# Attention kernel: the division by the softmax sums on GpSimd, and GpSimd's long operations in two halves

## The chip, the cores and the metric

The kernel runs on one core of a Trainium2 chip. The metric is the device time of one execution in microseconds (us). Five engines work side by side, each in its own program order: TensorE (PE, and PEld for its weight loads), VectorE (DVE), ScalarE (ACT), GpSimd (POOL) and SyncE (SP, which here only issues transfers). They wait for each other on semaphores.

## The reference, cut to what matters

One transformer layer over 32 images of 1025 tokens (1024 patches and a class token), width 64: an embedding with a state-space mixing stage, an attention stage, and a mixture of experts. The change touches the attention stage alone. There are 4 query heads of 16 columns and 2 key and value heads, and softmax is not approximated:

```
q, k = rope(h @ wq.T), rope(h @ wk.T);  v = h @ wv.T
scores = einsum('bhtd,bhsd->bhts', q, k) / sqrt(16)     # causal
att = softmax(where(causal, scores, -1e30))
y = einsum('bhts,bhsd->bhtd', att, v)
x = x + y @ wo.T
```

All matrices are computed as in the reference; the kernel sums exp(score - row maximum) * v first and divides by the sum of the exponentials afterwards. That division is what is moved.

## The kernel before

Three stages follow each other: mixing (to about 330 us), attention (about 330 to 1900 us) and the experts. Attention runs over 32 images m, two of which form a pair q.

**Per pair.** Operations on 128 x 1026 tiles (64 columns of each of two images in the partitions): ACT's affine, POOL's `add` (L1108), means and variances (PE, DVE), ACT's logarithms and roots in one burst (`logs`, `root`), POOL's `apply` twice (L1112), PE's `turn` and DVE's `turned`, and POOL's ten `split` steps (L1081 to L1097), which cut rotated queries and keys into three bf16 terms. All of POOL's operations named here have two inputs in SBUF and 1026 columns: 13 a pair.

**Per image.** A first pass finds row maxima: 41 times PE writes scores into one of two banks (`max`, L1453, L1456, L1448) and DVE takes the maximum from there (`take`, L1320, L1323, L1327). The maxima of an image become a shift (`shift` on DVE, `split_shift` on POOL, `shift_rows` on PE, `take_row` on ACT, `place` on SP). A second pass computes scores again (`score`, L1470), ACT takes the exponential (`exp`, L1165), POOL clears the upper triangle of diagonal blocks (`clear`, L1058), and PE sums probabilities times values (`values`, L1491). Passes of different images are interleaved: while image m is scored, the maxima of m + 1 are found.

**The end of a chunk.** The 1026 queries are done in three chunks of 384, 384 and 258. The value tiles carry a column of ones, so that the sums of the exponentials come out beside the products. `gather` (ACT, L1191) brings a chunk from PSUM to `unnormed`. `norm` (`normalize_chunk` on DVE) then turns it in blocks of 32 x 32 into `by_query` (L1342), takes the reciprocal of the sums (L1344), multiplies (L1346: both inputs, `by_query` and `den_recip`, lie in SBUF) and turns it back into `y` (L1351). `output` (PE, L1433) multiplies by the output weights, `residual` (DVE, L1359) adds to the image. There are 96 chunks, six a pair.

**What sets the order.** `attention_tasks` lists each task with an engine, a planned cost, a rank and what it must follow; `attention_plan` places at each step the task that can start earliest, the rank breaking ties. Each engine then runs its list in that order: nothing is rearranged at run time. A changed cost or a new task therefore moves rows on every engine.

Of the kernel before, what the change touches and what calls it, by code (L numbers as in the profile page):

```python
# [16 lines left out]
ALU = mybir.AluOpType  # L17
# [3 lines left out]
P = 128  # L21
# [6 lines left out]
TP = T + 1  # L28
# [3 lines left out]
NH, NKV, HD = 4, 2, 16  # L32
# [30 lines left out]
START = 8  # L63
# [581 lines left out]
HI, MID, LO = range(3)  # L645
# [23 lines left out]
Q_CHUNKS = ((0, 384), (384, 768), (768, TP))  # L669
# [34 lines left out]
VALUE_GROUPS = value_groups()  # L704


def attention_tasks(images):
# [20 lines left out]
    for q in range(images // 2):  # L728
        at = 2 * q - 4.3
# [21 lines left out]
                 {0: earlier("split", q, 1, 6), 6: ("split", q, 1)}.get(c))  # L751
        for step in range(10):
            r, x = divmod(step, 5)
            task("pool", ("split", q, step), 2.3, 2 * q - 1.9 + step / 10,
                 ("turned", q, (5, 8)[r]) if x == 0 else ("split", q, step - 1), ("split", q, step - 1) if step else None,
                 earlier("split", q, 1, 9), earlier("store_parts", q, 1, r) if x == 1 else None)
        for r in range(2):
# [2 lines left out]
    for m in range(images):  # L760
# [5 lines left out]
        for q in range(N_MAX):  # L766
            _, _, heads, _, n, _ = MAX_ITEMS[q]
# [12 lines left out]
        for t in range(N_SETS):  # L780
            c, j, _, n = SETS[t]
# [88 lines left out]
def attend(nc, chip, dram, images):  # L870
# [7 lines left out]
    with ExitStack() as ctx:  # L878
# [165 lines left out]
        def _(pool):  # L1044
# [15 lines left out]
            def split_shift(m):  # L1060
# [12 lines left out]
                pool.wait_ge(shift_steps, START + step + 4)  # L1073
                pool.tensor_tensor(sp3[:, LO, :], shift_rest[:, :], sp3[:, MID, :], ALU.subtract).then_inc(shift_steps, 1)

            def split_terms(q, r, x):
                held, step = (P, K_ROWS)[r], q * NSPLIT + 5 * r
                p3 = parts[r][0:held, :].rearrange("p (a n) -> p a n", a=3)
                if x == 0:
                    pool.wait_ge(shared_read, START + use_of["turn", q, (5, 8)[r]])  # L1080
                    pool.tensor_tensor(qk[0:held, :], by_cos[0:held, :], by_sin[0:held, :], ALU.add)\  # L1081
                        .then_inc(split_steps, 1)
                elif x == 1:
                    if q > 0:
                        pool.wait_ge(parts_stored, START + 32 * (q - 1) + 16 * (r + 1))
                    pool.tensor_tensor(p3[:, HI, :], by_cos[0:held, :], by_sin[0:held, :], ALU.add)\
                        .then_inc(split_steps, 1)
                elif x == 2:
                    pool.wait_ge(split_steps, START + step + 2)
                    pool.tensor_tensor(rest[0:held, :], qk[0:held, :], p3[:, HI, :], ALU.subtract)\  # L1090
                        .then_inc(split_steps, 1)
                elif x == 3:
                    pool.tensor_tensor(p3[:, MID, :], qk[0:held, :], p3[:, HI, :], ALU.subtract)\
                        .then_inc(split_steps, 1)
                else:
                    pool.wait_ge(split_steps, START + step + 4)
                    pool.tensor_tensor(p3[:, LO, :], rest[0:held, :], p3[:, MID, :], ALU.subtract)\  # L1097
                        .then_inc(split_steps, 1)

            nothing = pool.to_reg(0.0)  # L1100
            for kind, m, x in plan["pool"]:
                if kind == "clear":
                    clear_later(m, x)
                elif kind == "split_shift":
                    split_shift(m)
                elif kind == "add":
                    pool.wait_ge(affined, START + m + 1)
                    pool.tensor_tensor(pair_h[:, :], pair_h[:, :], pair_xc[:, :], ALU.add).then_inc(added, 1)  # L1108
                elif kind == "apply":
                    pool.wait_ge(rooted, START + 2 * m + x + 1)  # L1110
                    to = (pair_z, pair_hn[m % 2])[x]
                    pool.tensor_tensor(to[:, :], pair_xc[:, :], to[:, :], ALU.mult).then_inc(applied, 1)  # L1112
                elif kind == "split":
                    split_terms(m, *divmod(x, 5))

# [96 lines left out]
        def _(dve):  # L1212
# [123 lines left out]
            def normalize_chunk(m, c):  # L1336

                n, w = 3 * m + c, -(-(Q_CHUNKS[c][1] - Q_CHUNKS[c][0]) // 32) * 32
                cells = by_query[:, 0:w].rearrange("p (b r) -> p b r", r=32)
                ratio = den_recip[:, 0:w // 32]  # L1340
# [3 lines left out]
                dve.reciprocal(ratio, by_query[:, HD:w:32]).then_inc(inverted, 1)  # L1344
                dve.wait_ge(inverted, START + n + 1)
# [16 lines left out]
            for kind, m, x in plan["dve"]:  # L1362
                if kind == "turned":
                    take_turn(m, x)
                elif kind == "take":
                    take_max(m, x)
                elif kind == "shift":
                    take_shift(m)
                elif kind == "norm":
                    normalize_chunk(m, x)  # L1370
# [798 lines left out]
```

## Time and profile before

| | us |
|---|---|
| three timed runs, median | 3291.74 (3290.32 to 3297.04) |
| the profiled execution, its own time | 3295.1 |
| its span, first to last instruction | 3293.4 |
| PE busy | 2950.6 (90%) |
| DVE busy | 2382.4 (72%) |
| ACT busy | 1797.2 (55%) |
| POOL busy | 988.3 (30%) |

Shares are of the whole span. The busy time of a stretch is read from the view by stretches; a wait from the view of waits, which names the engine, what it waited for, the total, the count and the longest. Ends of matmuls are modelled, so a busy PE may still be short of its peak rate. The granted clock is a share of 2.4 GHz: 1.0 is that level, 0.5 is 1.2 GHz.

### The profile page before, as it was taken

What the parts mean: (1) busy time and instruction counts of PE and PEld (TensorE: products, weight loads), DVE (VectorE), ACT (ScalarE), POOL (GpSimd) and SP (SyncE); (2) the same over time, 40 slices, a digit from 0 to 9 for tenths busy, and PEclk for the clock granted to TensorE, in tenths of its full rate; (3) what the DMA queues carried; (4) which work ended last, traced back from release to release, by engine and by line L of the source; (5) the groups of instructions that cost most, each with busy time, mean ns of one, the idle gap of its engine ahead of it and who ended that gap; (6) DMA issues with size and microseconds to landing.
All of it is one profiled execution on the core that took longest, in us unless ns stands there. A gap on an engine that the chain in (4) does not pass through costs nothing. (4 is left out here: it accounts for less than half of the span.)

```text
span 3293.4 us, 48285 instructions
## 1 busy us (share of the span) xinstructions
PE 2950.6 (90%) x16735; PEld 1258.8 (38%) x16735; DVE 2382.4 (72%) x4419; ACT 1797.2 (55%) x2758; POOL 988.3 (30%) x1115
## 2 busy tenths in 40 slices
PE   6884479999999999999999869999999999999998
PEld 2331134444444444444444323333333333333333
DVE  3896368788788888888887446666777767666666
ACT  4661125566556665555655545555555555555555
POOL 0000344544454444545541212222222222222221
PEclk8997569889898988899989979999999999999999
DMA  3212253234433343333333010000000000000000
GB/s 124 88 69 70 72 108 62 65 79 84 84 69 74 79 83 78 75 74 73 74 59 49 12 35 26 26 26 26 26 26 26 26 26 26 26 26 26 26 26 14
DMA packets 76640, 176.76 MB, mean 54 GB/s; under 512 B 22736, under 2 KB 22736, under 8 KB 76272
## 3 DMA queue, kind: packets, MB, share of 16 engines
q1 hardware_dynamic: 75824, 171.19, 22.2%
q8 instruction: 136, 2.23, 0.3%
q10 hardware_dynamic: 576, 2.49, 0.3%
q14 instruction: 104, 0.85, 0.1%
HBM read 93.50 MB, written 71.21 MB: 50 GB/s over the span
## 5 line engine op out<-in xcount | busy, mean ns | idle before, releaser
L1165 ACT ACTIVATE a_probs<-psum 128x516 f32<-128x516 f32 (+5 forms) x1152 | 656.7, 598 | 471.3 <-PE psum L1470 459.5
L1771 ACT ACTIVATE e_gate<-psum,unscale 128x512 f32<-128x512 f32 (+2 forms) x712 | 483.9, 685 | 543.3 <-PE psum L2013 533.4
L2013 PE MATMUL psum<-e_halves,w 128*128 128x512 f16 (+2 forms) x2846 | 724.0, 380 | 29.3 <-ACT e_gate L1771 29.3
L1906 DVE SCALAR_TENSOR_TENSOR e_hidden<-psum,unscale,e_gate 128x512 f32<-128x512 f32 (+2 forms) x711 | 531.4, 747 | 255.1 <-PE psum L2013 167.2
L1453 PE MATMUL psum<-a_split 96*128 96x512 bf16 (+3 forms) x1536 | 522.0, 365 | 55.2 <-DVE a_maxima L1323 42.3
L1323 DVE TENSOR_REDUCE a_maxima<-psum 128x1 f32<-128x512 f32 (+2 forms) x704 | 462.7, 684 | 145.7 <-PE psum L1453 71.3
L1470 PE MATMUL psum<-a_split 99*128 99x258 bf16 (+5 forms) x2304 | 467.0, 288 | 32.4 <-ACT a_probs L1165 24.4
L2013 PEld LDWEIGHTS psum<-e_halves,w 128*128 128x128 f16 (+2 forms) x2846 | 286.7, 107 | 498.3 <-issue 149.5
L1058 POOL TENSOR_SCALAR_AFFINE_SELECT a_probs<-a_probs 128x256 f32<-128x256 f32 x512 | 204.1, 412 | 564.6 <-ACT a_probs L1165 561.4
L1320 DVE CUSTOM_DVE_ANT_0 a_allowed<-psum,a_causal 128x384 f32<-128x384 f32 (+1 forms) x512 | 301.5, 617 | 47.8 <-PE psum L1453 44.2
L1491 PE MATMUL psum<-a_probs,a_values 128*32 128x258 f32 (+4 forms) x4608 | 335.4, 405 | 0.0
L2023 PE MATMUL psum<-e_hidden,late 128*64 128x512 f32 (+1 forms) x1048 | 334.6, 609 | 0.5 <-DVE e_hidden L1949 0.5
L1734 POOL TENSOR_TENSOR e_added<-e_added,e_weighed 128x512 f32<-128x512 f32 x128 | 162.7, 1271 | 433.8 <-DVE e_weighed L1916 433.8
L1470 PEld LDWEIGHTS psum<-a_split 99*128 99x128 bf16 (+1 forms) x2304 | 199.3, 101 | 236.9 <-ACT a_probs L1165 109.8
L1453 PEld LDWEIGHTS psum<-a_split 96*128 96x128 bf16 x1536 | 158.5, 104 | 307.9 <-DVE a_maxima L1323 160.2
L1734 POOL TENSOR_TENSOR e_added<-e_weighed 128x512 f32<-128x512 f32 x64 | 81.3, 1271 | 648.5 <-DVE e_weighed L1916 648.5
L1916 DVE TENSOR_TENSOR e_weighed<-psum,e_spread 128x512 f32<-128x512 f32 x258 | 177.8, 689 | 97.9 <-PE psum L2031 52.5
L2027 PE MATMUL psum<-e_hidden,late 126*128 126x512 f32 (+1 forms) x392 | 206.9, 609 | 6.2 <-DVE e_hidden L1906 6.2
L1491 PEld LDWEIGHTS psum<-a_probs,a_values 128*32 128x32 f32 x4608 | 121.7, 112 | 153.2 <-issue 111.8
L1777 ACT ACTIVATE e_spread<-psum 128x512 f32<-128x512 f32 x258 | 153.9, 596 | 10.2 <-PE psum L1994 9.3
L1412 PE MATMUL psum<-a_pair_hn,late 128*128 128x342 f32 x288 | 123.9, 514 | 26.2 <-POOL a_pair_hn L1112 17.8
L2031 PE MATMUL psum<-e_hidden,late 126*64 126x512 f32 (+1 forms) x264 | 126.5, 600 | 1.5 <-DVE e_hidden L1906 0.3
(238 smaller groups left out, 3607.8 us busy)
## 6 DMA issues: line engine op xcount, KB each, us to landing
a_split<-scratch_parts SPq DMA_DIRECT2D x192, 128.2 KB, 4.6
scratch_parts<-a_parts SPq DMA_DIRECT2D x16, 769.5 KB, 3.9
a_split<-scratch_parts SPq DMA_DIRECT2D x192, 64.1 KB, 4.8
e_x<-scratch_x SPq DMA_DIRECT2D x17, 513.0 KB, 4.4
e_h<-scratch_h SPq DMA_DIRECT2D x17, 513.0 KB, 5.2
scratch_h<-h SPq DMA_DIRECT2D x16, 513.0 KB, 4.6
scratch_mixed<-o SPq DMA_DIRECT2D x16, 513.0 KB, 4.6
a_pair_h<-scratch_h SPq DMA_DIRECT2D x16, 513.0 KB, 3.7
```

Source lines behind the costliest of these rows:

```text
L1165: act.activation(pr[(2 * at + half) % RING][0:keys, :, 0:n], psum[0:keys, b:b + 2, 0:n], ACT.Exp, scale=HD ** -0.5).then_inc(exps, 1)
L1320: dve.tensor_tensor_reduce(allowed[at % 2][:, 0:n], got[:, 0:n], causal[:, 512 - n:512], 1.0, -3e38, ALU.add, ALU.max, mx[:, part, col:col ...
L1323: dve.tensor_reduce(mx[:, part, col:col + (heads - 1) * TILES + 1:TILES], got[:, 0:heads * n].rearrange("p (h n) -> p h n", h=heads), AX_X ...
L1453: ins = pe.matmul(to[:, a * n:(a + 1) * n], x[0:SPLIT, h + a, P * tile:P * (tile + 1)], x[0:SPLIT, NH + (h + a) // 2, first:first + n], st ...
L1470: ins = pe.matmul(bank[b][0:keys, 0:n], x[0:BIASED, NH + half, P * j:P * j + keys], x[0:BIASED, 2 * half + a, first:first + n], start=True ...
L1491: ins = pe.matmul(summed[32 * h:32 * (h + 1), first - lo:hi - lo], v[m % 2][:, j, h // 2, :], pr[(at + h // 2) % RING][:, h % 2, 0:n], sta ...
L1734: pool.tensor_tensor(added[f][:, :], (weighed[0] if p == 1 else added[f])[:, :], weighed[p][:, :], ALU.add).then_inc(adds, 1)
L1771: act.activation(gate[y % GATE_RING][0:held, :], bank[A_BANKS[y % 2]][0:held, :], ACT.Silu, scale=chip.unscale[0:held, 0:1]).then_inc(gate ...
L1906: dve.scalar_tensor_tensor(hidden[i][0:held, :], bank[B_BANKS[y % 2]][0:held, :], chip.unscale[0:held, 1:2], gate[y % GATE_RING][0:held, : ...
L2013: ins = pe.matmul(to[0:held, :], weights[:, at:at + held], cut(halves[slot][b], c), start=part == 0, stop=part == 1)
L2023: return pe.matmul(to[D * half:D * (half + 1)], w2(e // 2, FULL, half), h[e], start=start, stop=stop)
L2027: return pe.matmul(to, w2(PAIRS + q, held), h[NE + j][0:held], start=start, stop=stop)
```

## The change

`norm` becomes three tasks. `flip` on DVE does the first transpose and the reciprocal. `ratio` on POOL (`divide`) waits for the reciprocal and multiplies in place. `unflip` on DVE waits for the product and turns it back. The planner has each with a cost and a rank of its own, so POOL's and DVE's lists place them by themselves; `gather` of the next chunk now follows `flip` where it followed `norm`. Besides, POOL's operations over 1026 columns are issued as two instructions of 513 columns, one right behind the other (`by_halves`), the semaphore counted by the second; the planner's cost of a `split` step goes from 2.3 to 2.45.

```diff
-            task("pool", ("split", q, step), 2.3, 2 * q - 1.9 + step / 10,
+            task("pool", ("split", q, step), 2.45, 2 * q - 1.9 + step / 10,
...
-                 back("norm", m, c, 3, 1))
-            task("dve", ("norm", m, c), 0.4 + w * 0.0042, at, ("gather", m, c), back("output", m, c, 3, 1))
-            task("pe", ("output", m, c), 0.05 + w * 0.00175, at, ("norm", m, c), back("output", m, c, 3, 1))
+                 back("flip", m, c, 3, 1))
+            task("dve", ("flip", m, c), 0.3 + w * 0.0015, at - 0.2, ("gather", m, c), back("unflip", m, c, 3, 1))
+            task("pool", ("ratio", m, c), 0.1 + w * 0.0023, at - 0.5, ("flip", m, c))
+            task("dve", ("unflip", m, c), 0.05 + w * 0.0015, at - 0.1, ("ratio", m, c), back("output", m, c, 3, 1))
+            task("pe", ("output", m, c), 0.05 + w * 0.00175, at, ("unflip", m, c), back("output", m, c, 3, 1))
...
+            def by_halves(out, a, b, op):
+                for lo, hi in ((0, TP // 2), (TP // 2, TP)):
+                    ins = pool.tensor_tensor(out[:, lo:hi], a[:, lo:hi], b[:, lo:hi], op)
+                return ins
...
-                    pool.tensor_tensor(p3[:, HI, :], by_cos[0:held, :], by_sin[0:held, :], ALU.add)\
-                        .then_inc(split_steps, 1)
+                    by_halves(p3[:, HI, :], by_cos[0:held, :], by_sin[0:held, :], ALU.add).then_inc(split_steps, 1)
...
+            def divide(m, c):
+                n, w = 3 * m + c, chunk_width(c)
+                cells = by_query[:, 0:w].rearrange("p (b r) -> p b r", r=32)
+                ratio = den_recip[:, 0:w // 32].unsqueeze(2).to_broadcast([P, w // 32, 32])
+                pool.wait_ge(inverted, START + n + 1)
+                pool.tensor_tensor(cells, cells, ratio, ALU.mult).then_inc(scaled, 1)
...
-                dve.tensor_tensor(cells, cells, ratio.unsqueeze(2).to_broadcast([P, w // 32, 32]), ALU.mult)\
-                   .then_inc(scaled, 1)
...
+            def unflip(m, c):
+
+                n, w = 3 * m + c, chunk_width(c)
                 dve.wait_ge(scaled, START + n + 1)
```

Two places show what the planner made of it; line numbers after the change are those of the changed file. The first is DVE's list around the middle chunk of image 15. Before, the four steps of `norm` (`a_by_query`, `a_den_recip`, `a_y`) stand together between two takes of maxima (`a_maxima`):

```order
L1323 TENSOR_REDUCE a_maxima<-psum 128x1 x3
L1342 STREAM_TRANSPOSE a_by_query<-a_unnormed 128x384
L1344 RECIPROCAL a_den_recip<-a_by_query 128x12
L1346 TENSOR_TENSOR a_by_query<-a_by_query,a_den_recip 128x384
L1351 STREAM_TRANSPOSE a_y<-a_by_query 128x384
L1323 TENSOR_REDUCE a_maxima<-psum 128x1
```

The multiplication is gone from DVE. After the change three takes and a copy of a variance stand between the two transposes:

```order
L1355 STREAM_TRANSPOSE a_by_query<-a_unnormed 128x384
L1357 RECIPROCAL a_den_recip<-a_by_query 128x12
L1335 ISA a_allowed,a_maxima<-psum,a_causal 128x512
L1335 ISA a_maxima 128x1
L1302 COPY a_pair_var<-psum 128x342
L1335 ISA a_allowed,a_maxima<-psum,a_causal 128x512
L1335 ISA a_maxima 128x1
L1335 ISA a_allowed,a_maxima<-psum,a_causal 128x512
L1335 ISA a_maxima 128x1
L1365 STREAM_TRANSPOSE a_y<-a_by_query 128x384
```

In the last chunk of the same image, later on DVE, nothing stands between them:

```order
L1338 TENSOR_REDUCE a_maxima<-psum 128x1 x2
L1355 STREAM_TRANSPOSE a_by_query<-a_unnormed 128x288
L1357 RECIPROCAL a_den_recip<-a_by_query 128x9
L1365 STREAM_TRANSPOSE a_y<-a_by_query 128x288
L1338 TENSOR_REDUCE a_maxima<-psum 128x1 x2
```

Here DVE's second transpose follows its reciprocal at once, so it has no other work while POOL multiplies.

The second place is POOL's list in the same stretch, the second five `split` steps of a pair (64 partitions). Before:

```order
L1058 AFFINE_SELECT a_probs<-a_probs 128x2x128 x8
L1081 TENSOR_TENSOR a_qk<-a_by_cos,a_by_sin 64x1026
L1086 TENSOR_TENSOR a_parts<-a_by_cos,a_by_sin 64x1026
L1090 TENSOR_TENSOR a_rest<-a_qk,a_parts 64x1026
L1093 TENSOR_TENSOR a_parts<-a_qk,a_parts 64x1026
L1097 TENSOR_TENSOR a_parts<-a_rest,a_parts 64x1026
L1068 TENSOR_TENSOR a_shift_down<-a_zeros,a_shift 128x33
```

Each step becomes two instructions, and the multiplication of the same middle chunk stands behind two steps and ahead of the fifth:

```order
L1064 AFFINE_SELECT a_probs<-a_probs 128x2x128 x5
L1084 TENSOR_TENSOR a_rest<-a_qk,a_parts 64x513 x2
L1084 TENSOR_TENSOR a_parts<-a_qk,a_parts 64x513 x2
L1111 TENSOR_TENSOR a_by_query<-a_by_query,a_den_recip 128x384
L1084 TENSOR_TENSOR a_parts<-a_rest,a_parts 64x513 x2
L1074 TENSOR_TENSOR a_shift_down<-a_zeros,a_shift 128x33
```

The clears of diagonal blocks now stand between the first steps of this group, and the shift of the next image still follows the group's end.

## Rows read from the trace of the kernel before

**Rows 1.** Stretches of 200 us in mid-attention; the first line names the columns.

```profile
core 0: us, PE busy (x) PEld busy (x) DVE busy (x) ACT busy (x) POOL busy (x), PEclk, DMA share, GB/s
...
800.00:1000.00 200.00, 188.83 (x1490) 90.32 (x1487) 165.24 (x363) 117.41 (x204) 96.59 (x125) 0.92 0.38 80
1000.00:1200.00 200.00, 187.36 (x1512) 90.35 (x1510) 166.34 (x369) 117.96 (x206) 101.37 (x124) 0.92 0.35 73
```

**Rows 2.** The view of waits, 480 to 1900 us: total, times, longest.

```profile
POOL a_probs L1058 <- ACT a_probs L1165: 561.4, 219, 14.5
...
PEld psum L1453 <- DVE a_maxima L1323: 150.7, 303, 1.9
...
PE psum L1453 <- DVE a_maxima L1323: 40.6, 93, 1.6
...
PE psum L1433 <- DVE a_y L1351: 6.4, 3, 2.4
```

**Rows 3.** Groups by shape, DVE: count, busy us, mean ns, idle before.

```profile
L1323 DVE TENSOR_REDUCE a_maxima<-psum 128x1 f32<-128x512 f32 x512 | 334.1, 681 | 75.7 <-PE psum L1453 71.3
...
L1346 DVE TENSOR_TENSOR a_by_query<-a_by_query,a_den_recip 128x384 f32<-128x384 f32 x64 | 60.4, 944 | 2.2
...
L1346 DVE TENSOR_TENSOR a_by_query<-a_by_query,a_den_recip 128x288 f32<-128x288 f32 x32 | 27.9, 873 | 1.1
```

**Rows 4.** The view of line L1346: shortest, median, longest in ns.

```profile
L1346 DVE TENSOR_TENSOR a_by_query<-a_by_query,a_den_recip x96: 457/558/2378, 497.4 to 1892.2; 128x384 f32<-128x384 f32 x64, 128x288 f32<-128x288 f32 x32
```

**Rows 5.** The timeline at the middle chunk of image 15: start, us, what.

```profile
1180.83 2.37 POOL L1086 TENSOR_TENSOR a_parts<-a_by_cos,a_by_sin 64x1026 bf16<-64x1026 f32 x1
...
1181.24 2.37 DVE L1346 TENSOR_TENSOR a_by_query<-a_by_query,a_den_recip 128x384 f32<-128x384 f32 x1
...
1183.64 0.58 DVE L1351 STREAM_TRANSPOSE a_y<-a_by_query 128x384 f32<-128x384 f32 x1
1184.14 0.65 DVE L1323 TENSOR_REDUCE a_maxima<-psum 128x1 f32<-128x512 f32 x1
...
1184.85 0.11 PEld L1453 LDWEIGHTS psum<-a_split 96*128 96x128 bf16 x1 [1.82 <-DVE a_maxima L1323]
1184.86 0.61 PE L1453 MATMUL psum<-a_split 96*128 96x512 bf16 x1 [1.54 <-DVE a_maxima L1323]
```

**Rows 6.** The view of line L1351, the transpose back.

```profile
L1351 DVE STREAM_TRANSPOSE a_y<-a_by_query x96: 478/578/580, 499.5 to 1892.7; 128x384 f32<-128x384 f32 x64, 128x288 f32<-128x288 f32 x32
```

**Rows 7.** The timeline at the last chunk of image 14.

```profile
1161.14 1.44 DVE L1346 TENSOR_TENSOR a_by_query<-a_by_query,a_den_recip 128x288 f32<-128x288 f32 x1
```

**Rows 8.** Stretches of about 4.5 us, in the pair of images 14 and 15.

```profile
1158.60:1163.10 4.50, 4.50 (x53) 3.41 (x55) 4.17 (x8) 2.48 (x7) 4.06 (x7) 1.00 1.09 121
...
1181.00:1185.50 4.50, 2.64 (x26) 0.94 (x23) 4.43 (x6) 2.47 (x5) 4.42 (x2) 0.92 0.00 0
1185.50:1190.00 4.50, 4.50 (x24) 1.56 (x26) 3.54 (x11) 2.01 (x4) 4.18 (x3) 0.70 0.02 4
...
1203.40:1207.90 4.50, 4.08 (x16) 1.49 (x14) 3.63 (x7) 4.46 (x5) 0.00 (x0) 0.50 1.10 157
```

**Rows 9.** Groups by shape, POOL: count, busy us, mean ns, idle before.

```profile
L1058 POOL TENSOR_SCALAR_AFFINE_SELECT a_probs<-a_probs 128x256 f32<-128x256 f32 x512 | 204.1, 412 | 564.6 <-ACT a_probs L1165 561.4
L1734 POOL TENSOR_TENSOR e_added<-e_added,e_weighed 128x512 f32<-128x512 f32 x128 | 162.7, 1271 | 433.8 <-DVE e_weighed L1916 433.8
...
L1112 POOL TENSOR_TENSOR a_pair_hn<-a_pair_xc,a_pair_hn 128x1026 f32<-128x1026 f32 x16 | 37.8, 2364 | 0.0
...
L1068 POOL TENSOR_TENSOR a_shift_down<-a_zeros,a_shift 128x33 f32<-128x33 f32 x32 | 8.2, 256 | 130.7 <-DVE a_shift L1334 130.7
```

**Rows 10.** The timeline of POOL: the `add` of two pairs that follow each other.

```profile
1136.21 2.36 POOL L1108 TENSOR_TENSOR a_pair_h<-a_pair_h,a_pair_xc 128x1026 f32<-128x1026 f32 x1 [0.74 <-ACT a_pair_xc L1132]
...
1225.75 2.36 POOL L1108 TENSOR_TENSOR a_pair_h<-a_pair_h,a_pair_xc 128x1026 f32<-128x1026 f32 x1 [0.73 <-ACT a_pair_xc L1132]
```

More of the change, by code:

```diff
@@ L704, with chunk_width @@
 VALUE_GROUPS = value_groups()
+def chunk_width(c):
+    return -(-(Q_CHUNKS[c][1] - Q_CHUNKS[c][0]) // 32) * 32
 def attention_tasks(images):
@@ L1080, in split_terms @@
                     pool.wait_ge(shared_read, START + use_of["turn", q, (5, 8)[r]])
-                    pool.tensor_tensor(qk[0:held, :], by_cos[0:held, :], by_sin[0:held, :], ALU.add)\
-                        .then_inc(split_steps, 1)
+                    by_halves(qk[0:held, :], by_cos[0:held, :], by_sin[0:held, :], ALU.add).then_inc(split_steps, 1)
                 elif x == 1:
@@ L1085, in split_terms @@
                         pool.wait_ge(parts_stored, START + 32 * (q - 1) + 16 * (r + 1))
-                    pool.tensor_tensor(p3[:, HI, :], by_cos[0:held, :], by_sin[0:held, :], ALU.add)\
-                        .then_inc(split_steps, 1)
+                    by_halves(p3[:, HI, :], by_cos[0:held, :], by_sin[0:held, :], ALU.add).then_inc(split_steps, 1)
                 elif x == 2:
                     pool.wait_ge(split_steps, START + step + 2)
-                    pool.tensor_tensor(rest[0:held, :], qk[0:held, :], p3[:, HI, :], ALU.subtract)\
-                        .then_inc(split_steps, 1)
+                    by_halves(rest[0:held, :], qk[0:held, :], p3[:, HI, :], ALU.subtract).then_inc(split_steps, 1)
                 elif x == 3:
-                    pool.tensor_tensor(p3[:, MID, :], qk[0:held, :], p3[:, HI, :], ALU.subtract)\
-                        .then_inc(split_steps, 1)
+                    by_halves(p3[:, MID, :], qk[0:held, :], p3[:, HI, :], ALU.subtract).then_inc(split_steps, 1)
                 else:
                     pool.wait_ge(split_steps, START + step + 4)
-                    pool.tensor_tensor(p3[:, LO, :], rest[0:held, :], p3[:, MID, :], ALU.subtract)\
-                        .then_inc(split_steps, 1)
+                    by_halves(p3[:, LO, :], rest[0:held, :], p3[:, MID, :], ALU.subtract).then_inc(split_steps, 1)
+            def divide(m, c):
[4 more added lines that the diff above has]
+                pool.tensor_tensor(cells, cells, ratio, ALU.mult).then_inc(scaled, 1)
             nothing = pool.to_reg(0.0)
@@ L1105, in _ @@
                     split_shift(m)
+                elif kind == "ratio":
+                    divide(m, x)
                 elif kind == "add":
                     pool.wait_ge(affined, START + m + 1)
-                    pool.tensor_tensor(pair_h[:, :], pair_h[:, :], pair_xc[:, :], ALU.add).then_inc(added, 1)
+                    by_halves(pair_h, pair_h, pair_xc, ALU.add).then_inc(added, 1)
                 elif kind == "apply":
@@ L1111, in _ @@
                     to = (pair_z, pair_hn[m % 2])[x]
-                    pool.tensor_tensor(to[:, :], pair_xc[:, :], to[:, :], ALU.mult).then_inc(applied, 1)
+                    by_halves(to, pair_xc, to, ALU.mult).then_inc(applied, 1)
                 elif kind == "split":
@@ L1334, in take_shift, with flip @@
                 dve.tensor_reduce(shift[:, :], mx.rearrange("p a m -> p m a"), AX_X, ALU.max).then_inc(shift_taken, 1)
[L1336 to L1340, printed above, removed]
+            def flip(m, c):
+                n, w = 3 * m + c, chunk_width(c)
                 dve.wait_ge(unnormed_ready, START + n + 1)
@@ L1343, in normalize_chunk @@
                 dve.wait_ge(turned, START + n + 1)
-                dve.reciprocal(ratio, by_query[:, HD:w:32]).then_inc(inverted, 1)
-                dve.wait_ge(inverted, START + n + 1)
-                dve.tensor_tensor(cells, cells, ratio.unsqueeze(2).to_broadcast([P, w // 32, 32]), ALU.mult)\
-                   .then_inc(scaled, 1)
+                dve.reciprocal(den_recip[:, 0:w // 32], by_query[:, HD:w:32]).then_inc(inverted, 1)
+            def unflip(m, c):
+                n, w = 3 * m + c, chunk_width(c)
                 dve.wait_ge(scaled, START + n + 1)
@@ L1368, in _ @@
                     take_shift(m)
-                elif kind == "norm":
-                    normalize_chunk(m, x)
+                elif kind == "flip":
+                    flip(m, x)
+                elif kind == "unflip":
+                    unflip(m, x)
                 elif kind == "residual":
```

## The prediction, made before the result was known

> **What bounds the kernel now.** I read the page first, then attention by stretches, then DVE's groups, then single chunks on the timeline. The change touches attention alone; the mixing stage and the experts keep their instructions, so their time is carried over. In the middle of attention PE is busy 188 of 200 us, DVE 165, ACT 117, POOL 97, at a granted clock of 0.92 [rows 1]. The reader is to see that no engine fills the time: PE has 12 us idle, DVE 35, and what ends the wait changes from place to place. The waits say who is late for whom. PE's matmuls of the maximum pass waited 40.6 us for DVE's takes in 93 places, their weight loads 150.7 us in 303 [rows 2]; PE waited for a chunk's `y` only three times, 6.4 us in all; POOL stood 561 us for ACT's exponentials. So DVE's queue is one of two or three things that bound attention, and POOL bounds nothing today.
>
> **The multiplication leaves DVE.** The 96 multiplications take 60.4 + 27.9 = 88.3 us of DVE [rows 3]. Their durations have two parts. Over all, the median is 558 ns, the shortest 457, the longest 2378 [rows 4]; with 558 ns for 384 columns and 457 for 288 their own time is 64 x 0.558 + 32 x 0.457 = 50.3 us. The other 38.0 us (24.7 in the 384-column ones, 13.3 in the 288-column ones) is standing. The timeline shows for what: at 1181.24 us the multiplication starts while POOL's 2.37 us `split` step is running; that step ends at 1183.20, the multiplication at 1183.61, after 2.37 us in place of 0.56 [rows 5]. The transpose behind it, with one input, never exceeds 580 ns [rows 6]. DVE's two-input operation is therefore held by POOL's long operations; this is the operation that leaves. The other case is 1.44 us in place of 0.46 [rows 7].
>
> What of this lies on the path? In the 2.37 us case, PE's next matmul of the maximum pass idled 1.54 us, released by DVE's take [rows 5], against 1.81 us of standing: 85%. Over that stretch DVE is busy 4.43 of 4.50 us and PE only 2.64 [rows 8]. I take 85% of 24.7 = 21 us. In the other case PE is busy 4.50 of 4.50 us in the same stretch [rows 8], though with modelled ends; I take a third of 13.3 = 4 us. Together 25 us; the bounds are 0 and 38.
>
> The own time of 50.3 us counts only where DVE is the late one. DVE is busy 83% on average [rows 1], and both stretches shown around a chunk's end are fuller, 4.17 and 4.43 of 4.50 us [rows 8]. Bounds 0 and 50; I take half, 25 us, since behind a faster DVE stands PE, with 6% idle, and ACT, whose logarithm burst fills 4.46 of 4.50 us at half clock once a pair and doesn't move [rows 8].
>
> **The hand-over to POOL.** No row shows a multiplication with a repeated second input on POOL. The nearest have two plain inputs: 256 ns at 33 columns, 1271 at 512 [rows 9], which is 2.12 ns a column and gives 1.00 us at 384 columns and 0.80 at 288, as an estimate. From below, POOL's one-input clear of 256 columns takes 0.41 us, or some 0.6 at 384; from above, a whole long operation takes 2.36 [rows 9]. I take the estimate. POOL gains 64 x 1.00 + 32 x 0.80 = 90 us of work.
>
> DVE now waits at `unflip`, with its takes of maxima queued behind, and behind those PE's `max` matmuls, then its scores. POOL's product waits in turn for what stands before it in its list: in the shown place two whole `split` steps, elsewhere clears that wait for ACT. The lists show what covers this: at the middle chunk three takes and a copy, at the last chunk of an odd image nothing. That last kind comes once a pair: 16 x (0.80 - 0.46) = 5.4 us of DVE, of which half, 3 us, on the path. In the other 80 I count two takes at 0.68 us [rows 3] as cover, 1.36 us. POOL is in a long operation for 13 x 2.55 = 33 us of a pair. A pair takes 89.5 us [rows 10], so 37% of the products meet one, with 1.27 us still to run on average. They lack 1.27 + 1.00 - 1.36 = 0.91 us: 80 x 0.37 x 0.91 = 27 us, half of it on the path, 13. Together a cost of 16 us. The lower bound is 0: all covered. The upper bound is the slower rival below.
>
> **The halves.** Two operations of 513 columns take 2 x 1.273 = 2.55 us in place of 2.36 [rows 9]: 0.18 us, 208 times, 38 us of POOL. With the product, POOL goes from 97 to some 115 of 200 us, and its 561 us of standing for ACT [rows 2] hide that; if that cover were gone, the 38 us would reach `clear`, and PE's value sums behind it. Nothing can slip between two halves, for they are issued together, and the DVE operation that a long hold delayed has left. I cost the halves at 0, with 0 to 10 us as bounds. `gather` following `flip` rather than `norm` frees `unnormed` no later than today. The queue of SP keeps its transfers; the shift of the next image still has POOL's `split` steps ahead of it, as before.
>
> A page speaks against the halves: the Trainium skill, Trace Analysis, section Optimizing Scalar/DVE Operations, says that grouping into larger operations can help a saturated engine. POOL is idle half of the time here [rows 1], so only the 38 us above follow from it, and none in the sum.
>
> **The sum.** 25 + 25 - 16 - 0 = 34 us. Against the profiled execution, 3295.1 us with 1.7 us around its span, that gives 3261. That execution ran 3.4 us above the median of the timed runs, so in their terms 3291.7 - 34 = **3258 us**.
>
> **The rivals.**
> *All of it counts.* DVE is the bound nearly everywhere, the cover is whole: 88 us, 3204. For it: DVE's full stretches. Against it: PE's 94% and the stretch at 1203 us, where ACT is full and DVE has time.
>
> *Nothing is gained.* The time that DVE wins goes to waits for PE and ACT, and the rearranged lists lose elsewhere what the chunk ends win: 3290. For it: PE's weight loads waited often though PE itself idled little [rows 2]. The Trainium skill leans this way: in Trace Analysis, section Optimizing Scalar/DVE Operations, it warns that GpSimd and VectorE share a read port, so moving work between those two might not help. What the trace says of that: the operation that was held is itself the one moved, and the transposes that stay show no hold [rows 6].
>
> *The hand-over stays on the path (slower).* Place: DVE at `unflip`, POOL behind a `split` step or behind a clear whose exponential is late. If a chunk stands for 1.27 + 1.00 us uncovered, it loses 2.27 - 0.92 (88.3 us over 96) = 1.35 us; times 96 is 130 us, a third of it on the path +43: 3335. It decides from a mean stand of 0.92 us on. For it: the two `split` steps ahead of the product in the shown place, and the empty place at the last chunk. Against it: the takes in between elsewhere. The Trainium skill's GPSIMD Engine Reference, section 4.1 Engine selection, would keep elementwise multiplications on VectorE, as GpSimd is about half as fast; the rows here agree, 1.00 against 0.56 us. By that alone, a product never covered, 96 chunks would lose some 0.4 us each, 40 us, about this rival's time.
>
> *The change doesn't do what it says*: the repeated input makes POOL's product much slower, up to the 2.36 us of the bound. That ends in the slower rival's time and shares its chance.
>
> **How the numbers follow.** The forecast (a gain between 7 and 75 us) has 0.62, the full gain 0.08, no change 0.10, the slower rival 0.20. Chances of faster by over 0.2% (6.6 us, about what a measurement of this kernel can tell from no change): 0.70; within: 0.10; slower: 0.20. The range for 8 in 10 runs from 3212, near the full gain, to 3305, which takes in no change and the mild end of the slower case; some 0.05 lies below it and 0.13 above.
>
> **What would show it.** In the changed profile: no DVE operation in attention with two SBUF inputs, and none over 0.7 us on a 384- or 512-column tile; POOL's product near 1.00 us; the halves at 1.27; the 1.5 us idle of PE behind a held multiplication gone. DVE's waits for POOL at `unflip` should sum to about 30 us; over 90 us would make the slower rival right. DVE's busy share in the middle should fall from 165 to some 153 of 200 us while PE's rises. I am wrong if PE then waits at `output` for `y`, or if the shift of the next image is late behind POOL.

## The result, and the profile after

| | us |
|---|---|
| before, median of 4 runs | 3291.03 (3286.06 to 3297.04) |
| after, median of 4 runs | 3193.07 (3190.10 to 3197.74) |
| ratio | 0.9703, interval 0.9682 to 0.9724 |
| predicted | 3258 (3212 to 3305) |

The change made the kernel 98 us faster, nearly three times the forecast of 34, and beyond the range. All of it is in attention: the last residual ends at 1789 us in place of 1894, and 1400 us follow it in both kernels. The page of the changed kernel, with the granted clock by slices, and two stretches in the middle of attention:

```profile
span 3189.2 us, 48493 instructions
...
PE 2882.0 (90%) x16735; PEld 1236.5 (39%) x16735; DVE 2284.2 (72%) x4323; ACT 1797.6 (56%) x2758; POOL 1086.4 (34%) x1419
...
PEclk8997559999999999999999799999999999999999
```

```profile
1000.00:1200.00 200.00, 194.46 (x1598) 94.12 (x1600) 162.63 (x381) 125.32 (x221) 122.59 (x183) 0.97 0.40 83
1200.00:1400.00 200.00, 192.89 (x1625) 92.30 (x1617) 162.72 (x385) 127.89 (x222) 118.74 (x178) 0.99 0.38 81
```

Against [rows 1], the granted clock is 0.97 to 0.99 where it was 0.92. DVE is nearly as full as before (162.6 us where it was 165 to 166), because more of everything is done in 200 us; the sign that the prediction named, a fall to some 153, did not come. The fair comparison is a stretch of equal work. Ten pairs, from the `add` of the fifth to that of the fifteenth, are one in each kernel. Before:

```profile
595.50:1496.00 900.50, 847.45 (x6644) 402.93 (x6640) 740.68 (x1641) 533.44 (x921) 437.77 (x550) 0.91 0.37 77
```

After:

```profile
587.20:1421.00 833.80, 804.85 (x6648) 388.33 (x6641) 675.39 (x1581) 532.62 (x921) 499.15 (x741) 0.97 0.40 83
```

The first number behind the stretch is its length, then PE, PEld, DVE, ACT and POOL, and the granted clock. The same matmuls (6644 and 6648 recorded) need 66.7 us less. PE's idle time (length less busy) falls from 53.1 to 29.0 us: 24.1 us. PE's busy time falls from 847.5 to 804.9: 42.6 us, for the same work. The prediction has only the first of these two.

What the clock does to one matmul of the maximum pass can be read on the timeline of the kernel before, ahead of the idle time in [rows 5]; there the same shape took 0.61 us after the clock had fallen:

```profile
1180.66 0.38 PE L1453 MATMUL psum<-a_split 96*128 96x512 bf16 x1
```

Where the clock falls can be read along the granted clock of the ten pairs. Before, it falls 21 times. Nine falls come with PE fully busy: during the 18 matmuls of 32 columns that make an image's values (`project`, L1421, 2.1 us) or within 1.5 us of their end. Twelve come shortly after PE stood idle for 0.6 to 1.7 us; the place in [rows 5] is one. Five of the nine last 13 us and more, and each of these has about 1 us of PE's idle time in it. In all PE has 157 us at half clock (0.50). After the change it falls 13 times, each time at the same 18 matmuls (L1437 there), never after idle time; no fall is a long one, and the half clock comes to 44 us. One such place, in the changed kernel (the 18 matmuls with two neighbours, the clock after its fall, and a stretch with idle time behind it):

```profile
1149.90:1152.00 2.10, 2.10 (x20) 2.00 (x20) 1.38 (x4) 0.79 (x3) 1.41 (x3) 1.00 1.09 119
1153.00:1154.00 1.00, 1.00 (x4) 0.29 (x2) 0.76 (x2) 0.98 (x2) 0.41 (x1) 0.50 1.20 125
...
1157.00:1160.00 3.00, 2.01 (x13) 0.86 (x12) 2.79 (x5) 2.99 (x5) 0.94 (x2) 1.00 0.51 149
```

So the new lists differ from the old in where PE's idle time lies, and not only in its sum. The last line shows that 1 us of idle time, in three pieces, is not always followed by a fall.

The steps that the prediction named, in the changed kernel. POOL's product and its halves (line 1111, and one of the groups of line 1084), by shape:

```profile
L1084 POOL TENSOR_TENSOR a_pair_h<-a_pair_h,a_pair_xc 128x513 f32<-128x513 f32 x32 | 40.1, 1274 | 32.7 <-ACT a_pair_xc L1147 32.7
...
L1111 POOL TENSOR_TENSOR a_by_query<-a_by_query,a_den_recip 128x384 f32<-128x384 f32 x64 | 53.2, 832 | 157.8 <-DVE a_den_recip L1357 157.4
...
L1111 POOL TENSOR_TENSOR a_by_query<-a_by_query,a_den_recip 128x288 f32<-128x288 f32 x32 | 21.5, 673 | 17.2 <-DVE a_den_recip L1357 17.2
```

The product takes 0.83 and 0.67 us, less than the estimate of 1.00 and 0.80, and POOL waits 174.6 us for DVE's reciprocals: it is mostly early, not late. The view of waits, from 480 us to the end of attention, against [rows 2]:

```profile
PEld psum L1469 <- DVE a_maxima L1338: 107.6, 258, 1.1
...
DVE a_y L1365 <- POOL a_by_query L1111: 18.9, 33, 0.9
...
PE psum L1469 <- DVE a_maxima L1338: 17.1, 59, 0.6
...
PE psum L1449 <- DVE a_y L1365: 3.3, 2, 2.7
```

PE's matmuls of the maximum pass now wait 17.1 us for the takes of line 1338, in place of 40.6 for the same takes before; for the other large group of takes (L1335, L1320 before) they wait 10.2 us, where it was 7.7. DVE waits 18.9 us for POOL, never over 0.9.

### The profile page after: what moved, and what is told of

The parts are those of the page before. It is cut to its first block and busy times, and to the rows that moved or that the text cites. A ratio compares the mean times of both kernels' runs of the same rounds, so it can differ in the third digit from the quotient of the medians.

```text
span 3189.2 us, 48493 instructions
## 1 busy us (share of the span) xinstructions
PE 2882.0 (90%) x16735; PEld 1236.5 (39%) x16735; DVE 2284.2 (72%) x4323; ACT 1797.6 (56%) x2758; POOL 1086.4 (34%) x1419
## 5 line engine op out<-in xcount | busy, mean ns | idle before, releaser
L2029 PE MATMUL psum<-e_halves,w 128*128 128x512 f16 (+2 forms) x2846 | 723.1, 380 | 29.8 <-ACT e_gate L1787 29.8
L1469 PE MATMUL psum<-a_split 96*128 96x512 bf16 (+3 forms) x1536 | 485.8, 341 | 36.7 <-DVE a_maxima L1338 19.9
L1486 PE MATMUL psum<-a_split 99*128 99x258 bf16 (+5 forms) x2304 | 449.5, 279 | 19.4 <-ACT a_probs L1180 14.9
L1335 DVE CUSTOM_DVE_ANT_0 a_allowed<-psum,a_causal 128x384 f32<-128x384 f32 (+1 forms) x512 | 300.0, 615 | 60.6 <-PE psum L1469 57.6
L1507 PE MATMUL psum<-a_probs,a_values 128*32 128x258 f32 (+4 forms) x4608 | 326.3, 395 | 0.1
L1486 PEld LDWEIGHTS psum<-a_split 99*128 99x128 bf16 (+1 forms) x2304 | 188.3, 99 | 210.5 <-ACT a_probs L1180 99.5
L1469 PEld LDWEIGHTS psum<-a_split 96*128 96x128 bf16 x1536 | 152.0, 100 | 267.8 <-DVE a_maxima L1338 117.3
L1428 PE MATMUL psum<-a_pair_hn,late 128*128 128x342 f32 x288 | 125.7, 521 | 27.7 <-POOL a_pair_hn L1084 18.3
L1111 POOL TENSOR_TENSOR a_by_query<-a_by_query,a_den_recip 128x384 f32<-128x384 f32 (+1 forms) x96 | 74.8, 779 | 175.0 <-DVE a_den_recip L1357 174.5
```

The costliest lines, as they stand in the source:

```text
L1335: dve.tensor_tensor_reduce(allowed[at % 2][:, 0:n], got[:, 0:n], causal[:, 512 - n:512], 1.0, -3e38, ALU.add, ALU.max, mx[:, part, col:col ...
L1469: ins = pe.matmul(to[:, a * n:(a + 1) * n], x[0:SPLIT, h + a, P * tile:P * (tile + 1)], x[0:SPLIT, NH + (h + a) // 2, first:first + n], st ...
L1486: ins = pe.matmul(bank[b][0:keys, 0:n], x[0:BIASED, NH + half, P * j:P * j + keys], x[0:BIASED, 2 * half + a, first:first + n], start=True ...
L1507: ins = pe.matmul(summed[32 * h:32 * (h + 1), first - lo:hi - lo], v[m % 2][:, j, h // 2, :], pr[(at + h // 2) % RING][:, h % 2, 0:n], sta ...
L2029: ins = pe.matmul(to[0:held, :], weights[:, at:at + held], cut(halves[slot][b], c), start=part == 0, stop=part == 1)
```

## The experiments

The theories: **(1)** DVE's queue was the bound, so that the product's 88 us count one for one; **(2)** the planner's new lists bring most of it, wherever the product is done; under it, **(2a)** the place of the burst of logarithms in them, or **(2b)** the lists as a whole. Each kernel below was timed beside the kernel before; ratios are to that.

### The product left out, in the old lists

```diff
-                dve.tensor_tensor(cells, cells, ratio.unsqueeze(2).to_broadcast([P, w // 32, 32]), ALU.mult)\
-                   .then_inc(scaled, 1)
-                dve.wait_ge(scaled, START + n + 1)
```

> The kernel before, in its own order on every engine, with the multiplication left out of DVE's list: the sums of products are not divided, the rest is as before. Theory 1 (DVE's queue is the bound of attention, so the 88 us of multiplications count one for one): 3203 us, 0.973 of before. Theory 2 (the lists: the planner's new order is what brings most of it): the order is the old one here, so at most the 34 us of the prediction's sum, 3257 us, and a granted clock in attention that stays near 0.92.

This kernel leaves the division out. 3258.8 us, ratio 0.9912 (0.9893 to 0.9931): 31 us less. Its ten pairs:

```profile
584.70:1467.90 883.20, 850.27 (x6644) 404.17 (x6640) 685.60 (x1581) 532.30 (x921) 433.84 (x550) 0.91 0.37 78
```

DVE is 55 us lighter and the stretch 17 us shorter, all of it from PE's idle time, now 32.9 us (53.1 before); PE's busy time does not fall, and the clock stays. Theory 1 falls: even with nothing in the product's place, the old lists give a third of the gain.

### The product with one input in SBUF, in the old lists

```diff
-                dve.tensor_tensor(cells, cells, ratio.unsqueeze(2).to_broadcast([P, w // 32, 32]), ALU.mult)\
-                   .then_inc(scaled, 1)
+                dve.transpose(spare[:, 0:w], by_query[:, 0:w]).then_inc(scaled, 1)
```

> The kernel before, in its own order, with the multiplication replaced by a third transpose of the same tile into a spare one (one input in SBUF, 578 ns at 384 columns in place of 558): no division. DVE keeps its work and loses only the standing behind POOL's long operations, 38 us. Theory 1: 36 us less, 3255 us. The prediction's sum for this part: 25 us less, 3266 us. Theory 2: under 15 us less.

The division is left out here too. 3267.2 us, ratio 0.9924 (0.9908 to 0.9941): 23 us less. The transpose in its place, by shape:

```profile
L1347 DVE STREAM_TRANSPOSE a_spare<-a_by_query 128x384 f32<-128x384 f32 x64 | 37.0, 578 | 2.2
...
L1347 DVE STREAM_TRANSPOSE a_spare<-a_by_query 128x288 f32<-128x288 f32 x32 | 15.3, 479 | 1.1
```

Means of 578 and 479 ns in place of 944 and 873 [rows 3], in the same lists beside the same POOL operations: the standing came from the second input in SBUF. It is worth 23 us, close to the 25 of the prediction's term. The product's own 50 us add at most the other 8 of the run before, and the two intervals overlap, so that even these are not clear of the noise.

### The new lists, with the product back on DVE

```diff
                 elif kind == "ratio":
-                    divide(m, x)
+                    pass
...
+                dve.tensor_tensor(cells, cells, ratio, ALU.mult).then_inc(scaled, 1)
                 dve.wait_ge(scaled, START + n + 1)
...
-                for lo, hi in ((0, TP // 2), (TP // 2, TP)):
-                    ins = pool.tensor_tensor(out[:, lo:hi], a[:, lo:hi], b[:, lo:hi], op)
-                return ins
+                return pool.tensor_tensor(out[:, 0:TP], a[:, 0:TP], b[:, 0:TP], op)
```

> The changed kernel's lists on every engine, but the multiplication back on DVE, at the head of the second transpose, and POOL's long operations whole: POOL does no division. Theory 1: the 88 us come back, 3193 + 88 = 3281 us, near the kernel before. Theory 2: the lists keep most of the gain, 3230 us or less, with a granted clock of 0.96 or more in the middle of attention.

3208.1 us, ratio 0.9746 (0.9726 to 0.9767): the lists keep 82 of the 98 us with the same instructions on DVE. Its ten pairs, and its product:

```profile
592.20:1435.20 843.00, 813.83 (x6648) 391.11 (x6641) 703.89 (x1641) 533.12 (x922) 442.60 (x552) 0.96 0.40 82
```

```profile
L1363 DVE TENSOR_TENSOR a_by_query<-a_by_query,a_den_recip 128x384 f32<-128x384 f32 x64 | 36.7, 573 | 0.5
...
L1363 DVE TENSOR_TENSOR a_by_query<-a_by_query,a_den_recip 128x288 f32<-128x288 f32 x32 | 16.0, 501 | 0.5
```

The clock is at 0.96, PE's busy time 33.6 us shorter than before. The product is hardly held any more, although it has two inputs in SBUF and POOL's operations are long: the 96 take 52.7 us, where they took 88.3 [rows 3] and 50.3 would be without standing. A likely reason is that these lists were planned with a product on POOL at this place; it was not tested. Theory 2 holds. But the 82 us take in the end of the standing, which alone was worth 23 us in the old lists; how much of the 82 it makes here, no run separates.

### The hand-over and the halves

In the changed kernel, POOL's product and DVE's wait for it were left out:

```diff
                 elif kind == "ratio":
-                    divide(m, x)
+                    pass
...
-                dve.wait_ge(scaled, START + n + 1)
+                dve.wait_ge(inverted, START + n + 1)
```

> The changed kernel's lists, with POOL's multiplication and DVE's wait for it left out: no division. It prices the hand-over. The prediction counted 16 us for it on the path: 3177 us. If all of DVE's 18.9 us of waiting for POOL lie on the path, 3174 us; if the hand-over is covered, 3190 us.

This kernel leaves the division out. 3192.6 us, ratio 0.9703 (0.9689 to 0.9718): the same as with the hand-over, within intervals of 5 to 7 us. The hand-over is covered. Next, the changed kernel with POOL's long operations whole, by the last lines of the diff under "The new lists, with the product back on DVE":

> The changed kernel with POOL's operations over 1026 columns whole, the lists unchanged. The prediction costs the halves at 0 (0 to 10): 3193 us, at most 10 below. If the halves matter for when the product can start, over 3200 us.

3188.8 us, ratio 0.9692 (0.9677 to 0.9706): the fastest version run, though its interval overlaps the changed kernel's. The halves cost at most a few microseconds here; they bring nothing. Then the kernel before with the halves alone, in all of POOL's operations over 1026 columns:

```diff
-                    pool.tensor_tensor(pair_h[:, :], pair_h[:, :], pair_xc[:, :], ALU.add).then_inc(added, 1)
+                    by_halves(pair_h, pair_h, pair_xc, ALU.add).then_inc(added, 1)
```

> The kernel before with POOL's operations over 1026 columns in halves, its lists unchanged. The prediction says that nothing can slip between two halves. If a held product on DVE starts when the first half ends, the holding falls from 38 us by a third to a half: 3280 us, longest product under 1.9 us. If it stands to the end of the second half: 3290 us, longest product 2.4 to 2.6 us.

Ratio 1.0024 (0.9990 to 1.0058): no change in time can be told. The ten runs of this one program fall in two groups: five from 3277 to 3287 us, with a granted clock of 0.922 to 0.925 over the whole span, and five from 3308 to 3318, with 0.908 to 0.913. With every list the same, a clock lower by some 0.014 goes with some 30 us. The view of the product's line, in a run of the first group, and one held product beside the first half of a `split` step:

```profile
L1346 DVE TENSOR_TENSOR a_by_query<-a_by_query,a_den_recip x96: 457/557/1409, 496.6 to 1874.2; 128x384 f32<-128x384 f32 x64, 128x288 f32<-128x288 f32 x32
```

```profile
1167.61 1.27 POOL L1078 TENSOR_TENSOR a_parts<-a_by_cos,a_by_sin 64x513 bf16<-64x513 f32 x1
...
1167.89 1.41 DVE L1346 TENSOR_TENSOR a_by_query<-a_by_query,a_den_recip 128x384 f32<-128x384 f32 x1
```

The longest product falls from 2378 ns [rows 4] to 1409. The half shown ends at 1168.88 us and the product at 1169.30, 0.42 us behind it, while POOL's second half follows: the product gets through when the first half ends. The two halves take 2.82 us together here, 2.50 in the step ahead of them.

### What in the lists: the burst

One more dependence was put into the planner of the kernel before, for `logs`:

```diff
-             earlier("turn", q, 2, 8), earlier("project", 2 * q + 1, 4))
+             earlier("turn", q, 2, 8), earlier("project", 2 * q + 1, 4),
+             ("exp", 2 * q - 4, 3) if q > 1 else None)
```

> The kernel before, product on DVE, with one dependence added in the planner: a pair's burst of logarithms follows the fourth exponential of the image that starts then, where it followed the first. Theory 2a (what the changed lists bring is the burst's place: three scores further into the next image, after which the clock falls for 3 us in place of 10 to 17): most of the 82 us that the lists alone gave, 3225 us, half clock under 8 us a pair. Theory 2b (the lists bring it in many places, by letting the maxima run ahead and parting the two transposes): under 25 us, 3270 us.

3275.6 us, ratio 0.9957 (0.9943 to 0.9972): 13 us less. Moving the burst in the old lists does little. In the changed kernel, the dependence was put on `exp`:

```diff
-                     back("exp", m, x, 2 * N_SETS, 1))
+                     back("exp", m, x, 2 * N_SETS, 1),
+                     ("logs", m // 2 + 2, 0) if m % 2 == 0 and x == 1 and m // 2 + 2 < images // 2 else None)
```

> The changed kernel, with the second exponential of the image that starts then made to follow the burst in the planner, so that the burst stands where it stood before the change. Theory 2a: half clock of 10 us and more a pair returns and most of the lists' gain is lost, 3255 us or more. Theory 2b: under 25 us lost, 3215 us.

3238.1 us, ratio 0.9842 (0.9826 to 0.9858): 45 us of the gain are lost, between the two expectations. Ten pairs:

```profile
590.10:1458.70 868.60, 845.20 (x6658) 396.15 (x6657) 679.63 (x1581) 534.35 (x923) 498.81 (x742) 0.92 0.38 80
```

PE's idle time is the lowest of all these kernels (23.4 us), its busy time is back at 845, with the clock at 0.92. It falls at the 18 matmuls of `project` in 14 of 15 cases, but nine of these falls are long ones, with 0.8 to 1.0 us of idle time in them; PE has 147 us at half clock. This list loses through the clock alone. That seemed to speak for 2a, so the burst itself was taken away, by two plain copies in place of the two logarithms, and the two roots over one column each (the numbers that follow are then not those of the reference):

```diff
-                act.activation(pair_z[:, :], pair_var[:, :], ACT.Ln, bias=chip.v("ln_eps"))
+                act.activation(pair_z[:, :], pair_var[:, :], ACT.Copy, scale=0.01)
...
-                act.activation(to[:, :], to[:, :], ACT.Exp, scale=-0.5).then_inc(rooted, 1)
+                act.activation(to[:, 0:1], to[:, 0:1], ACT.Exp, scale=-0.5).then_inc(rooted, 1)
```

> The kernel before, its own lists, with the burst of logarithms nearly left out: two plain copies of 1026 columns in place of the two logarithms, and the two roots over one column each. The numbers that follow from it are not those of the reference. ACT's work falls by about 5 us a pair, 75 us in all. If the burst at its old place is what the lists suffer from: 3220 us or less, half clock of 16 us a pair down to 8 or less, and within 55 us of the changed kernel without the burst. If the burst is only where the standing shows: 3260 us or more, 80 us or more above the changed kernel without it.

> The changed kernel with the same burst left out in the same way. If its lists already hide the burst: 3160 to 3180 us. If they too pay for it: under 3150 us.

Before: 3279.5 us, ratio 0.9966 (0.9956 to 0.9976). Changed: 3189.1 us, ratio 0.9693 (0.9671 to 0.9715). Without the burst the two lists are still 90 us apart; the changed kernel, at 3189, met neither of its two expectations and gains at most the 4 us that lie within the intervals. Ten pairs of the kernel before without it:

```profile
588.50:1480.00 891.50, 841.96 (x6644) 401.97 (x6640) 739.80 (x1641) 487.66 (x901) 438.06 (x550) 0.92 0.37 78
```

ACT has 46 us less to do, and the clock is where it was (0.92 against 0.91). Theory 2a falls: the place of the burst is not a cause by itself; asking for another place moves much else in the list. Two later places, in the changed kernel with whole operations, bear that out; the edit is that of the first diff of this section, with 5 and 7 in place of 3:

> The changed kernel with POOL's long operations whole, and the burst made to follow the sixth exponential of the image in the planner (in the changed kernel it follows the fourth). If later is better still: under 3180 us. If the gain is a matter of this one list: 3200 us or more.

> As the last, with the burst behind the tenth exponential (the planner puts it there when the eighth is asked for). If later is better still: under 3180 us. If the gain is a matter of the list as a whole: 3200 us or more, with half clock of 8 us or more a pair.

3223.0 us (0.9798, 0.9781 to 0.9816) and 3247.7 us (0.9871, 0.9852 to 0.9890): worse by 34 and 59 us than the same kernel without the dependence.

### What in the lists: costs and parting

```diff
-            task("dve", ("norm", m, c), 0.4 + w * 0.0042, at, ("gather", m, c), back("output", m, c, 3, 1))
+            task("dve", ("flip", m, c), 0.3 + w * 0.0015, at - 0.2, ("gather", m, c), back("unflip", m, c, 3, 1))
+            task("dve", ("unflip", m, c), 0.05 + w * 0.0015, at - 0.1, ("flip", m, c), back("output", m, c, 3, 1))
```

> The kernel before with the product still on DVE, but the chunk's end as two tasks in the planner (first transpose and reciprocal; product and second transpose) at the changed kernel's planned costs and ranks, and no task on POOL. The burst of logarithms stays at its old place in this list. If parting and the lower planned cost are what the lists bring beside the burst's place: about 37 us less (82 less the 45 that the burst's place gave back), 3253 us. If POOL's task in the planner is needed for the better lists: under 10 us less, 3280 us or more.

3248.6 us, ratio 0.9879 (0.9863 to 0.9895): 42 us less, with the product on DVE and nothing on POOL. Parting the chunk's end and planning it cheaper is together worth half of the lists' gain. The lower cost without the parting:

```diff
-            task("dve", ("norm", m, c), 0.4 + w * 0.0042, at, ("gather", m, c), back("output", m, c, 3, 1))
+            task("dve", ("norm", m, c), 0.35 + w * 0.003, at, ("gather", m, c), back("output", m, c, 3, 1))
```

> The kernel before with nothing but the planned cost of the chunk's end lowered from 0.4 + 0.0042 a column to 0.35 + 0.003, the sum of the changed kernel's two DVE tasks. The work is the same. If the lower planned cost brings better lists by letting the maxima run ahead: 20 us or more less, 3270 us. If not: within 10 us of before.

3279.3 us, ratio 0.9969 (0.9956 to 0.9982): the lower planned cost by itself brings 11 us.

```diff
-            task("pool", ("split", q, step), 2.45, 2 * q - 1.9 + step / 10,
+            task("pool", ("split", q, step), 2.3, 2 * q - 1.9 + step / 10,
```

> The changed kernel with the planned cost of POOL's split step back at 2.3; only the lists change, the burst then follows the second exponential and not the fourth. If the burst's place decides: between 3193 and the 3238 of the burst at its old place, near 3220 us, half clock of 8 us or more a pair. If the lists are good as long as the burst is not ahead of the next image's scores: 3200 us or less.

3229.1 us, ratio 0.9820 (0.9798 to 0.9842): one planned cost of 2.3 in place of 2.45, with the same instructions, costs 36 us. Its ten pairs:

```profile
587.50:1451.10 863.60, 832.56 (x6646) 401.13 (x6640) 674.35 (x1581) 529.62 (x921) 496.71 (x741) 0.93 0.38 80
```

Again PE's busy time and the clock make the difference to the changed kernel: 27.7 of 29.8 us. Here the clock falls 16 times, ten of them behind more than 1 us of PE's idle time.

### An attempt to hold the clock up

```diff
-                    for a in range(heads):
+                    again = 3 if m % 2 == 1 and 10 <= q < 20 else 1
+                    for a in [a for _ in range(again) for a in range(heads)]:
```

> The kernel before, its own lists, with ten items of PE's maximum pass (those beside the burst of logarithms, in odd images) multiplied three times over into the same bank, so that PE has work while it would wait for DVE's takes. If the clock's fall after the burst is what costs (the half clock of 16 us a pair slows PE and is itself brought on by PE's idling): the half clock goes under 8 us a pair and 3 to 4 us a pair are won, 3240 us. If the clock is only a companion: no gain, 3290 us or more, since 28 us of matmuls or so are added.

3331.9 us, ratio 1.0130 (1.0106 to 1.0153). It doesn't settle its question:

```profile
594.50:1525.80 931.30, 889.35 (x6984) 424.94 (x6980) 745.10 (x1641) 533.75 (x921) 439.49 (x550) 0.93 0.36 74
```

The clock rose by 0.02 only, and PE is busy 42 us longer with the added matmuls: too much work for too little clock. What it would gain with the clock held up by itself remains untried.

## Why the prediction was wrong in size

**"The multiplication leaves DVE", 25 us for the standing: right.** The one-input run gives 23 us.

**25 us for the product's own time: too large.** Leaving the product out altogether brings at most 8 us more than taking the standing away. DVE's full stretches did not mean that its time counts half.

**"The hand-over to POOL", a cost of 16 us: it is 0.** Where the planner puts too few takes between, DVE waits 0.9 us at most; its waits of 18.9 us in all hide in its slack, as the kernel without the hand-over is no faster. These two errors cancel: in the old lists the product is worth 31 us, close to the sum of 34, and that is luck. In the new lists, which have ended most of its standing already, it is worth 3208.1 - 3188.8 = 19 us.

**The halves at 0 to 10 us: right (4 us, within the intervals). "Nothing can slip between two halves": wrong.** A waiting operation of DVE slips in between: 1409 ns where 2378 was the longest. And a cost came with the halves that the prediction did not count as a term: the planned 2.45 for a `split` step in place of 2.3 moves the lists, and is worth 36 us.

**The step that failed is a term put at nothing without a reason: the rearranged lists.** The sum, 25 + 25 - 16 - 0, takes them as a carrier of the product only; they appear in a rival alone, as a loss. With the product still on DVE they are worth 82 us. One part of that is the prediction's own first term, reached another way: the standing ends in these lists. The larger part of what the stretch gains is PE's busy time, which the prediction took as given ("behind a faster DVE stands PE, with 6% idle"). It fell by 42.6 us over ten pairs for the same matmuls, as the clock went from 0.91 to 0.97, and this came with the lists: 33.6 of the 42.6 us are there with the product still on DVE. The rows to see it in were [rows 1] and [rows 8], with 0.92 over hundreds of microseconds and 0.50 in one stretch. A clock of 0.92 is half speed for 16% of the time, since it has two levels; with PE the fullest engine, up to 8% of attention lay there (an estimate, for a PE that is always busy), more than PE's idle time. The prediction read the 0.92 and gave it no term, and so had no rival in which the gain exceeds DVE's own 88 us.

**The rivals.** "All of it counts" came nearest in time (3204) and is wrong in mechanism. The rule of the Trainium skill's Trace Analysis, that moving work between GpSimd and VectorE might not help, is half borne out: with the new lists given, moving the product is worth 19 of the 98 us, the lists that came with it 82. That GpSimd is slower (the Trainium skill's GPSIMD Engine Reference, section 4.1 Engine selection) shows in the rows, 0.83 against 0.56 us, though that is 1.5 times and not the two that the section states (the prediction's 1.00 us was an estimate); it costs nothing where other work covers it.

**What stays open.** Which trait of a list keeps the clock up is seen but not proven. In the ten pairs of the two kernels the difference is that falls behind PE's idle time, and long falls with idle time in them, are gone after the change. No run set this one thing by itself, and why PE's idle time lies better in the new lists was not traced to a row of the planner. Parting the chunk's end, planned costs and single dependences move the time by 10 to 60 us without a change of work, and the place of the burst, the best candidate, was ruled out as the cause by itself. That the clock costs the time is read from the slower matmuls (0.61 against 0.38 us), from PE's busy time for equal work in each of these kernels, and from the two groups of runs of one program; the one attempt to raise the clock in an otherwise unchanged kernel failed.

## What to carry to other kernels

A planner that orders work greedily makes a changed cost or a split task a change of the whole program: before putting a gain down to the edit, run the new order with the old work, and the old order without the work. Where PE is the fullest engine and its granted clock is below 1, compare stretches of equal work and separate PE's idle time from its busy time; the second is not a constant. Then look at what stands ahead of each fall of the clock. A two-input operation on DVE whose longest duration is several times its median may be held by a long operation of GpSimd: the timeline tells. Here halving the GpSimd operations cut the longest hold, though it gained no time that could be told.

## What the runs showed of the hardware

A product on DVE with both inputs in SBUF stood while a POOL operation with SBUF inputs ran: up to 2378 ns beside whole operations, up to 1409 beside halves of 1274, against 557 free. A transpose with one input in the same place in the program never stood (means 578 and 479 ns). The granted clock fell at two kinds of place: with PE fully busy at 18 matmuls of 32 columns, and shortly after 0.6 to 1.7 us of idle time. Not expected: POOL's product with a second input repeated 32 times over took 832 ns at 384 columns, less than the 1000 that were estimated for plain inputs from [rows 9]; plain inputs were not run at this size.
